# Attend of one pair of batches moved to the end of its step, into a bank of the keys, with the transposes of the probabilities in one group

**Trace summary.** The page is one execution under the profiler, slowest core; times in us unless marked ns, Lnnn a source line. Parts: engine busy times, 40 slices in busy tenths (PEclk is TensorE's granted clock), DMA queues, the critical chain, the costliest instruction groups (busy, mean ns, idle before and its releaser), DMA issues.

```text
span 753.0 us, 17504 instructions
## 1 busy us (share of the span) xinstructions
PE 731.1 (97%) x7017; PEld 556.1 (74%) x7017; DVE 409.5 (54%) x832; ACT 327.0 (43%) x641; POOL 246.8 (33%) x195
## 2 busy tenths in 40 slices
PE   8999999999999999999999999799999999999996
PEld 7887687777787787788778778545765467888885
DVE  5725455445445436445445545638277886657554
ACT  5436145235235335325425523501556655445452
POOL 2622551451452353254155156300487000000000
PEclk9999999999999999999999999999999999999999
DMA  8440211220220220220221133000020025455431
GB/s 335 140 168 5 92 37 57 92 71 20 91 76 16 91 91 0 91 91 9 81 91 31 59 146 141 16 1 1 1 85 1 2 86 152 132 152 189 142 124 57
DMA packets 17957, 61.44 MB, mean 82 GB/s; under 512 B 2176, under 2 KB 4864, under 8 KB 14848
## 3 DMA queue, kind: packets, MB, share of 16 engines
q1 hardware_dynamic: 17200, 58.81, 23.1%
q10 hardware_dynamic: 720, 2.10, 0.7%
HBM read 58.80 MB, written 2.10 MB: 81 GB/s over the span
## 4 chain that ended last, share of the span: by engine, by line
PE 94%; DVE 2%; ACT 2%; issue 1%; POOL 0%; DVEq 0%; POOLq 0%; ACTq 0%
PE bank L476 69%; PE bank L692 4%; PE bank L526 4%; PE bank L752 3%; PE bank L515 3%; PE bank L545 2%; PE bank L538 1%; PE bank L740 1%; PE bank L728 1%; PE bank L724 1%; PE bank L595 1%; ACT pbd L1002 1%; PE bank L656 1%; PE bank L627 0%; PE bank L662 0%
## 5 line engine op out<-in xcount | busy, mean ns | idle before, releaser
L476 PE MATMUL bank<-wvT,ctxT 128*128 128x512 f32 x768 | 188.1, 397 | 2.8 <-issue 2.8
L476 PE MATMUL bank<-ctxT,wkT 128*128 128x512 f32 x768 | 184.0, 395 | 0.0
L476 PEld LDWEIGHTS bank<-ctxT,wkT 128*128 128x128 f32 x768 | 141.9, 188 | 41.3 <-issue 12.4
L476 PEld LDWEIGHTS bank<-wvT,ctxT 128*128 128x128 f32 x768 | 140.6, 188 | 32.1 <-issue 3.7
L412 POOL TENSOR_TENSOR biasmask<-relbias,maskf 128x1028 f32<-128x1028 f32 x32 | 70.2, 2221 | 128.6 <-DVE ptdiag L1195 127.3
L870 ACT COPY V<-bank 128x512 f32<-128x512 f32 x64 | 37.6, 587 | 167.5 <-PE bank L476 167.3
L1174 DVE TENSOR_TENSOR Pn<-bank,biasmask 128x257 f32<-128x257 f32 x128 | 45.5, 419 | 98.1 <-PE bank L515 98.1
L476 PE MATMUL bank<-xn3T,wT 128*128 128x512 f32 x384 | 93.8, 396 | 1.4 <-DVE wT L1305 0.9
L476 PEld LDWEIGHTS bank<-xn3T,wT 128*128 128x128 f32 x384 | 71.8, 188 | 20.0 <-DVE wT L1305 1.7
L384 POOL TENSOR_TENSOR ctxT<-ctxs,ctxT 128x2048 fp32r<-128x2048 f32 x15 | 69.3, 4620 | 9.6 <-ACT qT L904 9.6
L865 ACT ACTIVATE kT<-bank,biases 128x512 f32<-128x512 f32 x64 | 44.0, 689 | 58.8 <-PE bank L515 31.2
(11 more groups left out here) (147 smaller groups left out, 922.4 us busy)
## 6 DMA issues: line engine op xcount, KB each, us to landing
ctxs<-in_ctx SPq DMA_DIRECT2D x15, 1024.0 KB, 4.8
w_int<-in_ffn_w SPq DMA_DIRECT2D x24, 512.0 KB, 3.7
w_scan<-in_ffn_w SPq DMA_DIRECT2D x16, 576.0 KB, 3.7
w_int<-in_ffn_w SPq DMA_DIRECT2D x24, 256.0 KB, 2.6
xres<-in_x_bt SPq DMA_DIRECT2D x2, 1024.0 KB, 12.2
xres<-in_x_tb SPq DMA_DIRECT2D x1, 2048.0 KB, 8.7
masku<-in_mask SPq DMA_DIRECT2D x16, 64.2 KB, 4.1
wk_s<-in_wk SPq DMA_DIRECT2D x4, 256.0 KB, 5.3
```

Source lines behind the costliest of these rows:

```text
L476: ins = pe.matmul(dst, lhs(a), rhs(b), start=first and n == 0, stop=last and n == len(passes) - 1)
```

**Old kernel.**

| What | us |
|---|---|
| Time, median of 3 runs | 754.94 (754.68 to 755.5) |
| The profiled execution, its own time | 755.01 |
| Its span in the trace | 753.0 |
| TensorE matmuls busy | 731.1 (97% of the span) |
| VectorE busy | 409.5 (54%) |
| ScalarE busy | 327.0 (43%) |
| GpSimd busy | 246.8 (33%) |
| One step of a pair, 281.35 to 308.63 | 27.28, TensorE busy for all of it |
| Share of TensorE in the chain that ended last | 94% |
| VectorE in the last pair, 473.21 to 482.45 | no gap over 0.1 us apart from 0.1 to 0.2 at the maxima |

**Computes.**

```python
q = layernorm(x) @ Wq.T + bq;  k = ctx @ Wk.T + bk;  v = ctx @ Wv.T + bv     # 16 heads of 32
scores  = einsum('bhtd,bhsd->bhts', q, k) * scale + relative_bias + mask
weights = softmax(scores)                                                     # over 257 keys
x = x + (einsum('bhts,bhsd->bhtd', weights, v) + ...) @ Wo.T + bo
```

**Modification.** In each step the four groups of transposes stand together after the first group of values, the other three groups of values follow, and the attend comes last, just ahead of the next pair's scores. The attend writes bank 0 instead of bank 4; groups 0 and 2 of the keys use bank 1 and groups 1 and 3 bank 0. VectorE's `out_move` of pair p goes into step p+1, between the bias of the first batch's scores and its maxima, and group 1 of the keys waits for it (`o_moved`). In the last pair, the second batch's scores, which use banks 0 to 3, wait for it too.

```diff
                 pe.wait_ge(k_made, 4 * q + max(g - 1, 0))
...
+                if g == 1:
+                    if isinstance(q, int) and q == 1:
+                        pe.wait_ge(q_made, 2 * G)
+                    else:
+                        pe.wait_ge(o_moved, q - 1)
...
-                    ins = mm3(bank[g % 2][:], lambda a: wkT[:, a, m, g * P:(g + 1) * P],
+                    ins = mm3(bank[1 - g % 2][:], lambda a: wkT[:, a, m, g * P:(g + 1) * P],
...
                         pe.wait_ge(pt_made, 4 * p)
-                        pe.wait_ge(o_moved, p)
...
-            def attend(p, par):
+            def attend(p, par, at_k):
...
+                pe.wait_ge(k_made, at_k)
                 pe.sem_inc(passed, 1)
-                tail4 = bank[4][:, 2 * G * T:4 * G * T].rearrange("p (b g t) -> p b g t", b=2, g=G)
+                tail4 = bank[0][:, 2 * G * T:4 * G * T].rearrange("p (b g t) -> p b g t", b=2, g=G)
...
                 for g in range(1, G):
                     keys(q, g, 1 - par)
-                probs_turn(p, 0)
-                probs_turn(p, 1)
                 values(q, 0, 1 - par)
-                probs_turn(p, 2)
-                probs_turn(p, 3)
-                values(q, 1, 1 - par)
-                attend(p, par)
-                values(q, 2, 1 - par)
-                values(q, 3, 1 - par)
+                for n in range(4):
+                    probs_turn(p, n)
+                for i in range(1, 4):
+                    values(q, i, 1 - par)
+                attend(p, par, 4 * q + 4)
...
             scores(last, 0)
+            pe.wait_ge(o_moved, last)
             scores(last, 1, 0)
...
-            pe.wait_ge(w2_made, 1)
-            pe.transpose(bank[0][0:1, 0:P], wtop[:], ident[:]).then_inc(wtop_filled, 1)
-            attend(last, 1)
+            pe.wait_ge(w2_made, G)
+            pe.transpose(bank[3][0:1, 0:P], wtop[:], ident[:]).then_inc(wtop_filled, 1)
+            attend(last, 1, 4 * NPAIR)
...
-            def step(p):
+            def step(p, first=False):
                 bias_in_(p, 0)
+                if not first:
+                    out_move(p - 1, p)
                 maxes(p, 0)
...
                 scan(p)
-                out_move(p, p + 1)
...
             bias_in_(last, 0)
+            out_move(last - 1, last)
             maxes(last, 0)
```

More of the change, by code:

```diff
@@ L482, in keys @@
                 pe.wait_ge(k_made, 4 * q + max(g - 1, 0))
-                if isinstance(q, int) and q == 1 and g < 2:
-                    pe.wait_ge(q_made, G + 1 + g)
+                if g == 1:
[3 more added lines that the diff above has]
+                        pe.wait_ge(o_moved, q - 1)
+                if isinstance(q, int) and q == 1 and g == 0:
+                    pe.wait_ge(q_made, G + 2)
                 for m in range(DC):
-                    ins = mm3(bank[g % 2][:], lambda a: wkT[:, a, m, g * P:(g + 1) * P],
+                    ins = mm3(bank[1 - g % 2][:], lambda a: wkT[:, a, m, g * P:(g + 1) * P],
                               lambda b: ctxT[par][:, b, m, :], m == 0, m == DC - 1)
@@ L544, in attend @@
                                 h = g * HG + r
-                                ins = pe.matmul(bank[4][r * HD:(r + 1) * HD, (b * G + g) * T:(b * G + g + 1) * T],
+                                ins = pe.matmul(bank[0][r * HD:(r + 1) * HD, (b * G + g) * T:(b * G + g + 1) * T],
                                                 V[:, par, 2 * b + c, h * HD:(h + 1) * HD],
@@ L938, in step @@
                 act.wait_ge(s_filled, 2 * p + 2)
-                keys_out(p + 1, 0, bank[0])
+                keys_out(p + 1, 0, bank[1])
                 exps(p, 0)
-                keys_out(p + 1, 1, bank[1])
+                keys_out(p + 1, 1, bank[0])
                 exps(p, 1, (0, 1))
-                keys_out(p + 1, 2, bank[0])
+                keys_out(p + 1, 2, bank[1])
                 exps(p, 1, (2, 3))
-                keys_out(p + 1, 3, bank[1])
+                keys_out(p + 1, 3, bank[0])
                 if ctx_more:
@@ L1200, in out_move @@
                 dve.wait_ge(o_filled, p1)
-                dve.tensor_tensor(otail[:], bank[4][:, 2 * G * T:4 * G * T].rearrange("p (b g t) -> p b g t", b=2, g=G),
+                dve.tensor_tensor(otail[:], bank[0][:, 2 * G * T:4 * G * T].rearrange("p (b g t) -> p b g t", b=2, g=G),
                                   vtailT[:, bass.ds(2 * p, 2), :].unsqueeze(3).to_broadcast([P, 2, G, T]), ALU.mult
@@ L1204, in out_move @@
                 dve.wait_ge(otail_made, p1)
-                o4 = bank[4][:, 0:2 * G * T].rearrange("p (b g t) -> p g t b", b=2, g=G)
+                o4 = bank[0][:, 0:2 * G * T].rearrange("p (b g t) -> p g t b", b=2, g=G)
                 t4 = otail[:].rearrange("p b g t -> p g t b")
@@ L1229, in step @@
                 scan(p)
-                out_move(p, p + 1)
             dve.wait_ge(vt_made, 1)
-            with dve.Fori(0, NPAIR - 1) as p:
+            step(0, True)
+            with dve.Fori(1, NPAIR - 1) as p:
                 step(p)
@@ L1252, in _ @@
             dve.wait_ge(wtop_filled, 1)
-            dve.tensor_reduce(wtop1[:], bank[0][0:1, 0:P], AX.X, ALU.max).then_inc(wide_made, 1)
+            dve.tensor_reduce(wtop1[:], bank[3][0:1, 0:P], AX.X, ALU.max).then_inc(wide_made, 1)
             dve.wait_ge(wide_made, 1)
```

**Estimate beforehand.** TensorE was taken to bound the kernel, at 27.28 us a step. A gain of 3.75 us over 15 steps, less 1.3 us in the last pair, gave about 2.5 us net: 752.5 us, range 748.5 to 756.0.

**Outcome.** New time over old: 1.0094, so slower.

The changed kernel takes 762.36 us (760.88 to 762.94, 4 runs) against 754.99 us in the same runs: ratio 1.0094, 95% interval 1.0076 to 1.0111. It is slower by 7.4 us, where 752.5 was forecast.

A forecast was written before the change was run, and what follows sets the result against it.

The forecast's parts named there:

- Fewer switches between kinds of matmul save 0.25 us a step: TensorE's value matmuls in the loop: cut once instead of twice, 0.25 us saved a step (0 to 0.45), 3.75 over 15.
- Only what shortens TensorE's list, or makes it wait, moves the time: Loop step of a pair: TensorE is busy in all of its 27.28 us, so only its list or waits count.
- The wait for bank 0 is free in the loop: Second group of keys: bank 0 free some 3.7 us after the scores start, needed at 4.26, margin 0.6 us.
- The rival named as strongest: Loop, bank 0: no margin, TensorE stands 0.5 us each step with nothing gained, about 764 us; chance of slower 0.21.
- The last pair loses 1.3 us, as VectorE's list there grows by the move-out: Last pair: VectorE works almost without a gap, so out_move's 1.3 us lengthens the end.

**Why the prediction was wrong.**

The kernel became slower, 754.99 to 762.36 us, and two causes make up 6.4 of the 7.4 us. First, TensorE's loop jumped back between the 160 short matmuls of the attend and the 32 of the scores, with nothing long to cover the jump: moving the jump to between two groups of keys, with the order of the matmuls unchanged, took the kernel to 759.26 us. Second, the attend's result in a bank of the keys holds up the last pair: moving it out ahead of the biases there took the kernel to 759.23; both together took it to 756.01, a ratio of 1.0019 to the kernel before (0.9999 to 1.0039). A third loss, stalls in the first steps, whose code TensorE runs for the first time, and the low clock behind some of them, was removed by no run.

- *Fewer switches between kinds of matmul save 0.25 us a step.* Right, in size too: an undisturbed step went from 27.28 to 27.02 us, 3.9 us over 15 steps where 3.75 was forecast. With the attend put back ahead of the last values a step took 27.23 us, so most of the gain comes from moving the attend out of the values, not from the transposes in one group.
- *Only what shortens TensorE's list, or makes it wait, moves the time.* This is the first step that failed: of the waits, only those for VectorE were in the sum. The jump of the loop and the supply of TensorE's instructions stood there at nothing, without a reason. The jump cost about 0.5 us every second step, 3.2 us in all with the loop's end; before, 24 value matmuls stood ahead of it, and no step showed a cost.
- *The same term, in code run for the first time.* TensorE stops after the 321st matmul from the start of step 0 in both kernels, for 1.22 us before, in the values, and for 2.16 us after, in the attend. The reading is that TensorE uses up short matmuls faster than their instructions arrive. That each of the 27 such stalls ends 1.2 to 1.6 us after a packet of the instruction queue agrees with it; the supply itself was not varied. Long matmuls between attend and scores did not mend it: with the attend ahead of the last values, three stalls of 1.8 to 2.4 us remained in the first steps.
- *The clock.* Not in the forecast. Behind some of these stalls TensorE ran for some microseconds at a lower clock: in step 1 a mean of 0.69 over 5.5 us, and 12 matmuls took 4.18 us instead of 3.04. Stalls and clock in the first steps together cost 3.2 us more than before.
- *The wait for bank 0 is free in the loop.* Right: it was free 0.7 us before it was needed. The rival named as strongest, 0.5 us of that wait in every step and 764 us, came near the measured time by luck: its mechanism did not occur.
- *The last pair loses 1.3 us, as VectorE's list there grows by the move-out.* This is the second step that failed: right in kind, far too small. The last pair took 24.85 us instead of 18.65, 6.2 us more. The forecast left out that TensorE's second scores stand until VectorE has done both the biases (1.42 us) and the move-out (0.42 and 0.86). They waited 2.86 us, and just as long with the attend moved earlier and with the jump moved; before, they followed the first scores at once, and the product behind them waited 0.91 us. A stall of 2.13 us also came inside the first scores, which follow the attend directly; with the attend earlier it was gone. And the product took 5.19 us instead of 3.81 at the lower clock. With the move-out ahead of the biases the last pair took 20.99 us. Some 1.7 us come back behind the last pair in the profiled execution, as the output projection no longer starts at the low clock, but that is not the change's doing as far as is shown: with the move-out ahead of the biases it ran at a mean granted clock of 0.50 from 495.24 to 501.05.

The Trainium skill, Runtime: NRT & Kernel Launch, section Instruction fetch mechanics, says that TensorE's instructions come in blocks of 16 KiB ahead of need, mostly hidden because dispatch is slower than the refill. The packets of about 16 KB agree; that the refill is hidden does not hold here for the short matmuls of the attend, about 10 ns apart (128 in 1.28 us), where stalls of 1.8 to 2.4 us appear, in the kernel before too (1.92 us in the last pair's attend).

In the loop's first iteration the kernel before stands for 1.58 us behind the attend, and the kernel with the attend ahead of the last values for 1.98 us after the same number of matmuls, to one, but the changed kernel does not. There the packet was moved from 170.8 to 171.9, and TensorE came to that matmul only at 174.0; with the attend earlier it was moved from 172.3 to 173.6, and TensorE was there at 172.9. Open: when a packet is asked for, and so why it came earlier in the one kernel, can't be read from these traces.

**What to carry to other kernels.**

Long matmuls can hide more than the latency of other engines: here they also covered the jump of TensorE's loop, though 12 of them behind the attend did not do away with the stalls in code run for the first time. Before placing runs of very short matmuls side by side, look in the profile for waits without a releaser near them, for loop ends and for code run once, and put the loop's jump where long matmuls stand. When an intermediate result moves to a bank that the end of the kernel uses for something else, follow the waits through the last iteration, where nothing covers them.

**What the runs showed of the hardware.**

- Each of the five jumps of TensorE's loop left a gap of 0.43 to 0.55 us between short matmuls (the end of the loop 0.18), and none between groups of long ones, where all steps from step 3 on took 26.99 to 27.04 us. In the changed kernel, in the stretch from 170 to 430 us only two packets of about 16 KB of the instruction queue were moved, so the loop was not fetched again each time.
- The same stall of 2.38 us, inside the attend of step 0, was followed by full clock in one execution and by a mean of 0.68 in another. With the jump moved and the move-out first, the time went from 752.23 to 759.25 us over 10 runs as the mean granted clock went from 0.998 to 0.989, where the kernel before scattered by 0.8 us in its first runs and by 4.3 over 21. That the stalls make the wider scatter is likely, but not shown.
- 27 stalls of 1.2 to 2.4 us in code that TensorE runs for the first time each ended 1.2 to 1.6 us after a packet of the instruction queue had been moved.
